# The router of the last mixture, computed sequence by sequence inside the attention ahead of it

## What was changed

The last attention takes a `Router` object beside its own work. The load of `Wr` is issued in slot 0; GpSimd's pattern of ones (`pick`) is made in slot 50. The logits of sequences 0, 1 and 2 are computed in slots 69, 85 and 101 in a shared bank, with the two largest on VectorE just behind each. For the first half of the tokens (sequences 0 and 1) VectorE makes the weights in slots 88 to 94, ScalarE their exponential in slot 89, TensorE their transpose in slot 99 and ScalarE its copy in slot 100.

The mixture begins with the logits of sequence 3 and goes on to `hidden(0)`, with no filler products and no wait ahead of `weigh(0)`. The second half's weights are finished by VectorE between units 3 and 6, transposed after unit 9 and needed at unit 12. In the last normalization the statistics of four tiles are issued one after the other, then their four aggregates, the last alone linked. `pick` and the transposed weights lie in the weight buffer `fcw` and no longer in the arena. The filler products at the head of the last attention stay sixteen.

```diff
+S_PICK = 50
+S_LOGITS = (S_X1T + 2, 16 + S_X1T + 2, 32 + S_X1T + 2)
+S_WEIGHTS = 16 + S_X1T + 5
+S_COMB = 99
...
-                        keep_warm(nc, m, MX[c % NMX], (F_FIRST if side else 2 * WARM) if nm == 0 else F_STACK)
+                        keep_warm(nc, m, MX[c % NMX], fill if nm == 0 else F_STACK)
...
-    attention_pipeline(nc, m, jobs, "l1_", max_banks=2)
+    attention_pipeline(nc, m, jobs, "l1_", max_banks=2, side=lambda ctx: router)
...
+class Router:
+    def logits(self, bank, n):
+        for i in range(QT):
+            t = QT * n + i
+            ins = self.nc.tensor.matmul(bank[:, i * E1:(i + 1) * E1], self.m.xT[0][:, t * P:(t + 1) * P], self.wr[:, :],
+                                        start=True, stop=True)
+        return ins
+    def largest(self, link, t):
+        v = self.nc.vector
+        link(v.max(self.top[:, t, :], self.lg[:, t, :]))
+        link(v.max_index(self.idx[:, t, :], self.top[:, t, :], self.lg[:, t, :]))
+    def gaps(self, link, c):
+        v, ts = self.nc.vector, slice(4 * c, 4 * c + 4)
+        link(v.tensor_copy(self.idxf[:, ts, :], self.idx[:, ts, 0:2]))
+        v.tensor_tensor(self.w[:, ts, :], self.top[:, ts, 0:2], self.top[:, ts, 0:1].broadcast_to([P, 4, 2]),
+                        ALU.subtract).then_inc(self.dif, 1)
+    def exponentials(self, act, c):
+        ts = slice(4 * c, 4 * c + 4)
+        act.wait_ge(self.dif, c + 1)
+        self.nc.scalar.activation(self.w[:, ts, :], self.w[:, ts, :], ACT.Exp).then_inc(self.ex, 1)
+    def weights(self, dve, link, c):
+        v, ts = self.nc.vector, slice(4 * c, 4 * c + 4)
+        w, den = self.w[:, ts, :], self.den[:, ts]
+        dve.wait_ge(self.ex, c + 1)
+        link(v.tensor_reduce(den, w, AX.X, ALU.add))
+        link(v.reciprocal(den, den))
+        link(v.tensor_tensor(w, w, den.unsqueeze(2).broadcast_to([P, 4, 2]), ALU.mult))
...
+    def turn(self, pe, bank, c):
+        pe.wait_ge(self.split, c + 1)
+        for i in range(4):
+            ins = self.nc.tensor.transpose(bank[0:3 * E1, i * P // 2:(i + 1) * P // 2].bitcast(BF16),
+                                           self.cpart[:, 4 * c + i].rearrange("p l e -> p (l e)"), self.m.identb[:, :])
+        return ins
+    def turned(self, bank, c):
+        return self.nc.scalar.copy(self.combT[0:3 * E1, 512 * c:512 * c + 512], bank[0:3 * E1, 0:SEQ].bitcast(BF16))
+    def sync(self, sp, slot):
+        if slot == 0:
+            sp.dma_start(self.wr[:, :], self.out["wr"]).then_inc(self.w_in, 16)
+            sp.wait_ge(self.w_in, 16)
+    def gpsimd(self, pool, slot):
+        g = self.nc.gpsimd
+        if slot != S_PICK:
+            return
+        g.iota(self.iota_i[:, :], pattern=[[1, E1]], base=0, channel_multiplier=0).then_inc(self.iot, 1)
+        pool.wait_ge(self.iot, 1)
+        g.tensor_copy(self.iota_e[:, :], self.iota_i[:, :]).then_inc(self.iot, 1)
+        pool.wait_ge(self.m.last_loaded, 16)
+        g.memset(self.pick_words, 0.0).then_inc(self.picks, 1)
+        for l in range(3):
+            pool.wait_ge(self.picks, 1 + l)
+            g.affine_select(out=self.pick_e, in_=self.pick_e, compare_op=ALU.not_equal, fill=1.0, base=-E1 * l,
+                            pattern=[[-1, E1], [0, F1]], channel_multiplier=1).then_inc(self.picks, 1)
+        pool.wait_ge(self.picks, 4)
+    def tensor(self, pe, slot):
+        M1 = self.m.bank[7]
+        if slot in S_LOGITS:
+            n = S_LOGITS.index(slot)
+            pe.wait_ge(self.m1_read, self.m1_no["lg", n])
+            pe.wait_ge(self.w_in, 16)
+            pe.wait_ge(self.x1T_in, n + 1)
+            self.logits(M1, n).then_inc(self.m1_full, 1)
+        if slot == S_COMB:
+            pe.wait_ge(self.m1_read, self.m1_no["comb", 0])
+            self.turn(pe, M1, 0).then_inc(self.m1_full, 1)
+    def scalar(self, act, slot):
+        if slot == S_WEIGHTS + 1:
+            self.exponentials(act, 0)
+        if slot == S_COMB + 1:
+            act.wait_ge(self.m1_full, self.m1_no["comb", 0] + 1)
+            self.turned(self.m.bank[7], 0).then_inc(self.m1_read, 1)
+            act.wait_ge(self.m1_read, self.m1_no["comb", 0] + 1)
+            self.nc.scalar.sem_inc(self.cT_in, 1)
+    def vector(self, dve, slot):
+        m, v = self.m, self.nc.vector
+        link = chain(dve, m.dve_done, m.dve_count)
+        for n, first in enumerate(S_LOGITS):
+            if slot == first + 1:
+                dve.wait_ge(self.m1_full, self.m1_no["lg", n] + 1)
+                v.tensor_copy(self.lg[:, QT * n:QT * n + QT, :], m.bank[7][:, 0:QT * E1].rearrange("p (t e) -> p t e", e=E1)).then_inc(self.m1_read, 1)
+                dve.wait_ge(self.m1_read, self.m1_no["lg", n] + 1)
+                self.largest(link, QT * n)
+            if slot == first + 2:
+                self.largest(link, QT * n + 1)
+        if slot == S_WEIGHTS:
+            self.gaps(link, 0)
+        if slot == S_WEIGHTS + 2:
+            self.weights(dve, link, 0)
+        if slot == S_WEIGHTS + 4:
+            self.combination(dve, link, 0)
+        if slot == S_WEIGHTS + 6:
+            self.terms(link, 0)
...
+        U_TURN = 9
...
-            keep_warm(nc, m, B[7], 3 * WARM // 2)
-            pe.wait_ge(w_in, 16)
-            for i in range(TILES):
-                t.matmul(B[6][:, i * E1:(i + 1) * E1], x5T[:, i * P:(i + 1) * P], wr[:, :], start=True, stop=True).then_inc(lg_mm, 1)
-            pe.wait_ge(m.last_loaded, 16)
+            router.logits(B[7], BATCH - 1).then_inc(lg_mm, 1)
...
             hidden(0)
             hidden(1)
-            pe.wait_ge(split, 1)
-            for i in range(TILES):
-                ins = t.transpose(B[7][0:3 * E1, i * P // 2:(i + 1) * P // 2].bitcast(BF16),
-                                  cpart[:, i].rearrange("p l e -> p (l e)"), m.identb[:, :])
-            ins.then_inc(cT_mm, 1)
-            pe.wait_ge(picks, 4)
-            pe.wait_ge(cT_in, 1)
             weigh(0)
             weigh(1)
             for u in range(2, NU):
                 hidden(u)
+                if u == HT:
+                    pe.wait_ge(router.cT_in, 2)
                 weigh(u)
                 project(u - 2)
+                if u == U_TURN:
+                    router.turn(pe, B[7], 1).then_inc(cT_mm, 1)
...
-            act.wait_ge(dif, 1)
-            s.activation(w[:, :, :], w[:, :, :], ACT.Exp).then_inc(ex, 1)
+            router.exponentials(act, 1)
...
-            silu(0)
-            silu(1)
-            act.wait_ge(cT_mm, 1)
-            s.copy(combT[0:3 * E1, :], B[7][0:3 * E1, :].bitcast(BF16)).then_inc(cT_in, 1)
-            for u in range(2, NU):
+            for u in range(NU):
                 silu(u)
+                if u == U_TURN:
+                    act.wait_ge(cT_mm, 1)
+                    router.turned(B[7], 1).then_inc(router.cT_in, 1)
...
+            last = QT * (BATCH - 1)
+            dve.wait_ge(lg_mm, 1)
+            link(v.tensor_copy(router.lg[:, last:, :], B[7][:, 0:QT * E1].rearrange("p (t e) -> p t e", e=E1)))
+            for i in range(QT):
+                router.largest(link, last + i)
+            router.gaps(link, 1)
...
                 for i in range(4 * c, 4 * c + 4):
                     link(v.bn_stats(m.stats[:, i, :], x5[:, i, :]))
-                    link(v.bn_aggr(m.mv[:, i, :], m.stats[:, i, :]))
+                for i in range(4 * c, 4 * c + 4):
+                    ins = v.bn_aggr(m.mv[:, i, :], m.stats[:, i, :])
...
                 gated(u)
+                if u == 3:
+                    router.weights(dve, link, 1)
+                if u == 4:
+                    router.combination(dve, link, 1)
+                if u == 6:
+                    router.terms(link, 1)
...
```

More of the change, by code:

```diff
@@ L485, in keep_warm, with attention_pipeline @@
         nc.tensor.matmul(bank[:, :], m.identb[:, :], m.causal_qk[:, 0:4, :], start=True, stop=True)
-def attention_pipeline(nc, m, jobs, tag, max_banks, side=None):
+def attention_pipeline(nc, m, jobs, tag, max_banks, side=None, fill=16):
     ctx = ExitStack()
@@ L544, in attention_pipeline @@
         if side:
-            side.m1_no, side.m1_full, side.m1_read = m1_no, m1_full, m1_read
+            side.m1_no, side.m1_full, side.m1_read, side.x1T_in = m1_no, m1_full, m1_read, x1T_in
         block = ctx.enter_context(nc.Block())
@@ L981, in layer0_attention, with layer1_cross @@
         jobs.append(j)
-    attention_pipeline(nc, m, jobs, "l0_", max_banks=3, side=lambda ctx: ClassToken(nc, m, dram, ctx))
-def layer1_cross(nc, m):
+    attention_pipeline(nc, m, jobs, "l0_", max_banks=3, side=lambda ctx: ClassToken(nc, m, dram, ctx), fill=F_FIRST)
+def layer1_cross(nc, m, router):
     jobs = []
@@ L1544, in _, with __init__, combination, terms @@
             v.sem_inc(zf, 1)
-def top2_mixture(nc, m, out):
+class Router:
+    def __init__(self, nc, m, out, ctx):
+        self.nc, self.m, self.out = nc, m, out
+        sem = lambda n: m.ctx.enter_context(nc.semaphore("top_" + n))
```

(59 more changed lines are left out.)

## The computation

```python
x = layernorm(x + cross_attention(x, ctx_512, ...))      # 16 heads, keys and values from ctx_512
# mixture: xf is x as 1024 tokens
gate_logits = xf @ Wr                                     # 8 logits a token
w, idx = jax.lax.top_k(gate_logits, 2)
w = softmax(w)
comb = jnp.sum(w[:, :, None] * one_hot(idx, 8), axis=1)
h = einsum('nc,ech->neh', xf, W1); g = einsum('nc,ech->neh', xf, W3)
y = einsum('neh,ehc->nec', silu(h) * g, W2)
x = layernorm(x + einsum('nec,ne->nc', y, comb))
```

## The kernel as it stood

| | before |
|---|---|
| time, median of 3 runs | 661.14 us (659.48 to 666.18) |
| the profiled execution's own time | 660.22 us |
| its span | 658.4 us, 10324 instructions |
| TensorE matmul busy | 509.1 us (77%) |
| VectorE busy | 373.2 us (57%) |
| ScalarE busy | 218.7 us (33%) |
| GpSimd busy | 172.4 us (26%) |

### Profiler output for the unedited kernel

The page is one execution under the profiler, slowest core; times in us unless marked ns, Lnnn a source line. Parts: engine busy times, 40 slices in busy tenths (PEclk is TensorE's granted clock), DMA queues, the critical chain, the costliest instruction groups (busy, mean ns, idle before and its releaser), DMA issues. The chain is left out here.

```text
span 658.4 us, 10324 instructions
## 1 busy us (share of the span) xinstructions
PE 509.1 (77%) x3814; PEld 250.1 (38%) x3860; DVE 373.2 (57%) x840; ACT 218.7 (33%) x442; POOL 172.4 (26%) x251
## 2 busy tenths in 40 slices
PE   3899988888787878235998665948998774699994
PEld 2345444443343433111587422533233332333331
DVE  7555555665656671469667645355556722444464
ACT  2214344546455556110111051201146662212211
POOL 6633073263634221260000105007330001200000
PEclk9799999999899998766999896967559999889998
DMA  6311030454111000240000110003110000000000
GB/s 216 89 49 51 2 97 26 143 158 129 50 50 28 25 2 2 80 210 0 1 1 2 61 83 0 1 0 96 50 43 8 2 2 1 1 0 0 1 16 16
DMA packets 21969, 29.56 MB, mean 45 GB/s; under 512 B 2848, under 2 KB 18720, under 8 KB 21536
## 3 DMA queue, kind: packets, MB, share of 16 engines
q1 hardware_dynamic: 21920, 28.90, 14.3%
HBM read 15.52 MB, written 0.52 MB: 24 GB/s over the span
## 5 line engine op out<-in xcount | busy, mean ns | idle before, releaser
L959 DVE TENSOR_REDUCE nmax<-bank 128x2 f32<-128x512 f32 (+2 forms) x240 | 144.2, 626 | 108.6 <-PE bank L760 56.9
L865 ACT ACTIVATE arena<-bank 128x512 f32<-128x512 f32 (+2 forms) x256 | 128.5, 524 | 138.7 <-PE bank L764 88.9
L485 PE MATMUL bank<-causal_qk,identb 128*128 128x512 bf16 x210 | 80.5, 470 | 38.4 <-DVE moe_top L1245 16.0
L760 PE MATMUL bank<-arena 62*128 62x256 bf16 (+2 forms) x512 | 88.7, 271 | 11.1 <-DVE nmax L959 3.9
L764 PE MATMUL bank<-arena 64*128 64x256 bf16 (+2 forms) x512 | 85.1, 263 | 3.3 <-ACT arena L865 2.8
L803 PE MATMUL bank<-arena 128*32 128x256 f32 (+4 forms) x1088 | 62.7, 353 | 4.6 <-ACT arena L865 2.7
L760 PEld LDWEIGHTS bank<-arena 62*128 62x128 bf16 x512 | 32.1, 96 | 68.9 <-issue 47.1
L485 PEld LDWEIGHTS bank<-causal_qk,identb 128*128 128x128 bf16 x249 | 24.0, 110 | 75.3 <-issue 47.7
L632 POOL TENSOR_SCALAR_AFFINE_SELECT arena<-arena 128x256 f32<-128x256 f32 x64 | 25.8, 410 | 63.1 <-ACT arena L865 61.7
L607 POOL TENSOR_TENSOR arena<-qk,arena 128x512 bf16<-128x512 f32 x16 | 18.5, 1158 | 84.6 <-ACT arena L827 79.5
L764 PEld LDWEIGHTS bank<-arena 64*128 64x128 bf16 x512 | 33.0, 96 | 16.8 <-ACT arena L865 11.2
(11 more groups left out here) (281 smaller groups left out, 827.6 us busy)
## 6 DMA issues: line engine op xcount, KB each, us to landing
arena<-arena SPq DMA_DIRECT2D x96, 128.0 KB, 2.4
fcw<-in_fc1T SPq DMA_DIRECT2D x16, 256.0 KB, 3.3
arena<-in_fc2T SPq DMA_DIRECT2D x1, 4096.0 KB, 14.7
fcw<-in_last SPq DMA_DIRECT2D x1, 2304.0 KB, 8.4
w<-in_w SPq DMA_DIRECT2D x1, 1216.0 KB, 6.2
rows<-in_rows SPq DMA_DIRECT2D x1, 704.0 KB, 7.2
xT<-in_xT SPq DMA_DIRECT2D x1, 512.0 KB, 3.7
x<-in_x SPq DMA_DIRECT2D x1, 512.0 KB, 7.2
```

Source lines behind the costliest of these rows:

```text
L485: nc.tensor.matmul(bank[:, :], m.identb[:, :], m.causal_qk[:, 0:4, :], start=True, stop=True)
L760: mins = t.matmul(mout[:, i, :], stack_rows(m, nm, h0 + i, 0, MAX_ROWS)[:, qt * P:(qt + 1) * P], stack_rows(m, nm, h0 + i, 1, MAX_ROWS)[:, ...
L865: s.activation(m.prob[h % 8][:, 0:w], ST[c % NST][:, 0:w], ACT.Exp).then_inc(exps, 1)
L959: v.tensor_reduce(m.nmax[n % 2][:, qt, h0:h0 + nh], MX[c % NMX][:, 0:nh * (k1 - k0)].rearrange("p (h k) -> p h k", h=nh), AX.X, ALU.max, n ...
```

## Measured

Faster: a run takes 2.6% less time than it did.

| | before | after |
|---|---|---|
| median | 662.25 us (26 runs, 651.28 to 667.68) | 650.95 us (26 runs, 638.83 to 659.76) |
| profiled execution's own time | 660.22 us | 651.24 us |
| its span | 658.4 us, 10324 instructions | 649.5 us, 10328 instructions |
| mean granted clock in it | 0.887 | 0.887 |
| TensorE matmul busy | 509.1 us | 506.6 us |

The kernel is faster. The ratio of the quickest executions, those within 1.5% of each kernel's fastest, is 0.9742 (95% interval 0.9668 to 0.9816), which is 644.1 us on the 661.14 us of before. The medians of all runs have the ratio 650.95 / 662.25 = 0.983. The two differ because the quickest executions are not alike. Of the changed kernel they are three, 638.83, 641.83 and 642.57 us, at mean granted clocks of 0.914, 0.912 and 0.909.

The account below looks back on a forecast made before the run. The mixture was taken as bound by TensorE once its units run, and by the router before that. Terms 12.8 + 0.3 - 2.5, some 10.5 us less, gave 650.5 us, range 647.5 to 655.5.

Parts of the forecast that it names:

- The main cause, and the first step: Mixture's start: four logit records, not sixteen, precede hidden(0); hidden(3) starts near 568.6 us instead of 581.42, 12.8 us less.
- The clock at the mixture's start: Mixture's first 5 us: half clock after the change too, so hidden(0) and hidden(1) end near 565.0 us.
- The cost in the attention: Attention slots 69 to 101: logits, transpose and copy cost 2 us; loading Wr before the first stack transfers costs 0.5 us.
- The tail and the second half: End normalization gives 0.3 us; second half's weights, about 2.5 us on VectorE between units 3 and 6, fit its slack.
- The sum: Whole kernel: 12.8 + 0.3 - 2.5, some 10.5 us less, so 650.5 us.
- the clock outside the mixture's start: Stages other than the mixture's first 5 us: the prediction gave their clock no term of its own.
- The way to no gain: Attention slots: TensorE waits for ScalarE's copies, 7 us; half clock through first units, 4 us; 660.5 us; within 1%: 0.11.

## Looking back

### Why the prediction was right in its steps and its range was not

- **The main cause, and the first step: right.** The forecast was that hidden(3), the first unit in the steady period of the mixture, would start 12.8 us nearer to the end of the attention, because TensorE no longer passes through fillers, sixteen logit records and a wait for VectorE's small steps. Measured from the end of the last copy into xT to the start of hidden(3): 23.28 us before, 10.84 after, 12.44 us less. In five traces of this seam it was 10.1 to 11.3 us. This is the cause of the gain. With the whole router put back in that place, and no fillers, the stretch took 17.13 us and the kernel 657.08 us, where the changed kernel on the same chip took 651.85. So the router there is worth 6.3 us; the fillers, the rest ahead of hidden(0) and a clock fallen during the wait are the other 6.15.
- **The clock at the mixture's start: right.** It was assumed that the first 5 us of the mixture's products run at the lower of the clock's two levels (1.2 and 2.4 GHz) with fillers or without. After the change hidden(0)'s first two records took 2.05 us where they took 1.10 behind fillers. With the twelve fillers put back the seam grew by 3.12 us: they put the logits off by 5.08 us, and the logits and the first two units took 1.96 less. The Trainium skill, "TensorE: Matmul & The Clock Gate", Part 1 ("What's actually happening"), says that "the default state is throttled, and activity releases the throttle"; these records, 2.05 us for two after a stretch with little work and 1.10 behind fillers, agree.
- **The cost in the attention: the right kind, too small.** 2 us were put on logits, transpose and copy, and 0.5 on the load of Wr ahead of the first stack transfers. The load cost next to nothing: 0.32 of the 0.35 us by which the attention is late at its first copy is there before its first product. Between first and last copy the attention took 45.81 us with the router's work in it and 42.63 without, 3.2 us. About 2.0 of it are slots of TensorE and ScalarE that now hold more (0.35 and 0.65 for two logits, 0.77 for exponential, transpose and copy, the rest for the third logits). About 1.2 are TensorE's products of the last head group and the transposes behind them at the lower level (one batch of 16 records took 1.93 us where it took 1.07). The forecast of 2 us fits the first part and had no term for the second. This is read from the traces; in the times of whole executions at one mean clock (0.887) the kernel without this work is not quicker, 650.42, 650.79 and 653.77 us against 650.70, and why not stays open.
- **The tail and the second half: a gain, given back.** 0.3 us were expected from statistics issued one after the other, and the second half's weights were to fit into slack. The normalization gained 0.45 us (3.22 to 2.77). But the transpose after unit 9 is TensorE's work, and TensorE has no slack there: the two units behind it came 0.52 us late. From hidden(3) to the end it is the same 77.0 us, and 76.6 with the router back ahead of the units.
- **The sum.** 12.8 + 0.3 - 2.5 = 10.6 us was forecast, 650.5 us. Two traces at a mean clock of 0.887 differ by 8.9 us (12.4 less in the seam, 3.2 and 0.35 more in and before the attention), so the sum was 1.7 us too large. The medians of 26 runs differ by 11.3. That their 650.95 us lies within half a microsecond of the forecast is therefore in part luck.
- **The step that failed: the clock outside the mixture's start was put at nothing.** The forecast moved the clock for the first 5 us of the mixture alone. It left every other stage as one trace had it, gave no reason for that, and built the range, 647.5 to 655.5 us, from the sizes of the terms. The runs showed in its place that the clock of the untouched stages moves the time by more than the whole gain. The changed kernel ran between 638.83 and 659.76 us, at mean granted clocks of 0.914 and 0.878 (its lowest, 0.865, took 658.4 to 659.2), and the kernel before between 651.28 and 667.68. Two traces of one program, the kernel without router work in the attention, reach the last attention's first copy at 506.01 and at 522.40 us, 16.4 us apart, with clocks of 1.00 and 0.71 against 0.67 and 0.50 from 240 to 280 us. The quickest executions give 0.9742, or 644.1 us, below the range, because three of the changed kernel at 0.91 (mean 641.1 us) stand beside eleven of before (mean 658.1 us), of which eight are near 660 us. At equal mean clock on one chip the ratio was 0.981 to 0.987, which on 661.14 us is 649 to 653 us. So the mechanism held and its size nearly did.
- **The way to no gain did not happen.** It had the new uses of the shared bank hold TensorE up for 7 us; all the work in the slots took 2.0, and 1.2 with the clock. It also had the clock stay at half through the first units, 4 us more; in fact the last two records of hidden(1) already took 1.02 us, as in the steady period. The time stated for this way, 660.5 us, is a slip: 650.5 with 7 and 4 given back is 661.5.

### What to carry to other kernels

- A chain of small steps at the seam of two stages lengthens the seam (by 3.73 us here), and TensorE can then lose more in clock behind its wait (2.26 us here). If its inputs come sequence by sequence, its early parts can run in the stage before for less: 3.2 us in the attention and 0.5 for the second half's transpose, against 6.3 for the router at the seam.
- Fillers ahead of work that is itself dense mostly move the low clock from the work to the filler: here they put the work off by 5.1 us to save 2.0.
- Before giving a range, look at how far executions of the same program lie apart and at their mean clocks. Compare runs of like mean clock, and then the stretches of their traces, since even at one mean clock (0.887) the times of one kernel lie 3 to 4 us apart here.

### What the hardware showed that was not expected

- The same instructions, in the same order, took 42.63 us in one execution and 48.09 in another between the same two copies of the attention; the mean granted clock of its middle stretch was 1.00 in the first and 0.70 in the second. The Trainium skill, "TensorE: Matmul & The Clock Gate", Part 1, calls the window in which the chip watches TensorE "free-running", not reset when a kernel starts. The runs agree as far as they go: the stretches at the lower level lie at other places from execution to execution of one program (0.91 and 0.76 in the two halves from 240 to 280 us in one trace of the changed kernel, 0.67 and 0.50 in the other).
- A stage can be fully busy and at the lower level. In the last attention's first part the view of busy time has this line for the kernel before (the changed one has 10.00 us busy and 0.50 there too):

```profile
470.00:480.00 10.00, 10.00 (x32) 3.09 (x31) 5.87 (x14) 1.65 (x2) 0.00 (x0) 0.50 0.10 28
```

  The first busy time is TensorE's matmuls, 10.00 of 10 us, and the clock is 0.50. It fell while TensorE was at work: the clock was 1.00 from 452 to 460 us with 5.89 of 8 us busy, 0.66 from 460 to 464 with 3.52 of 4, and 0.50 from 464 to 484 with 20.00 of 20. The Trainium skill, "TensorE: Matmul & The Clock Gate", Part 1, gives a busy TensorE the upper level; in this stretch the measurement says otherwise, and it decides. Why the clock fell stays open.
- The load of Wr at the head of the attention, with the queue's program waiting for it, delayed next to nothing: from the load of the first product's weights to the first stack transfer it took 3.98 us with it (442.14 to 446.12) and 3.93 without (441.82 to 445.75).
